# Reordering the PE stream of an attention loop, and loading the second tile's mask rows ahead

**Profiler page.** One profiled execution on the slowest core, in us unless ns is written; L12 is line 12 of the kernel. 1 busy time (PEld: TensorE's weight loads), 2 busy tenths in 40 slices (PEclk: granted clock), 3 DMA queues, 4 the chain that ended last, 5 costly groups with the idle time before them and its releaser, 6 DMA issues.

```text
span 1382.3 us, 19780 instructions
## 1 busy us (share of the span) xinstructions
PE 1367.2 (99%) x6720; PEld 1177.1 (85%) x6720; DVE 909.4 (66%) x1957; ACT 452.6 (33%) x702; POOL 197.1 (14%) x234
## 2 busy tenths in 40 slices
PE   9999999999999999999999999999999999999998
PEld 7887888888888888898989889898898989888887
DVE  7956767767777777466575647566475736367874
ACT  4522212121222235343343414234243425243331
POOL 3500111311211222011011110201102020200000
PEclk9999999999999999999999999999999999999999
DMA  5907467557546665372617134351335253553101
GB/s 182 257 18 194 133 173 192 152 141 205 162 137 194 178 227 193 115 213 53 206 17 228 24 80 155 54 206 31 105 124 138 99 146 107 138 160 106 46 16 61
DMA packets 114420, 185.47 MB, mean 134 GB/s; under 512 B 13776, under 2 KB 47568, under 8 KB 114336
## 3 DMA queue, kind: packets, MB, share of 16 engines
q1 hardware_dynamic: 98064, 153.43, 35.5%
q0 software_dynamic: 9760, 18.93, 6.9%
q10 hardware_dynamic: 6528, 12.22, 3.1%
HBM read 129.82 MB, written 55.77 MB: 134 GB/s over the span
## 4 chain that ended last, share of the span: by engine, by line
PE 82%; issue 8%; DVE 4%; DMA 3%; POOL 2%; ACT 1%; SPq 1%; POOLq 0%; DVEq 0%; ACTq 0%
PE bank L305 74%; PE bank L1035 5%; DMA owners<-owner,idx 2%; DMA turned<-p_moved 1%; POOL slots L683 1%; PE bank L1026 1%; DMA p_moved<-turned 1%; ACT sc L1203 1%; SPq L452 1%; PE bank L867 0%; POOL owners L685 0%; PE bank L791 0%; PE bank L745 0%; DVE fill L1594 0%; DVE pT_l L1450 0%
## 5 line engine op out<-in xcount | busy, mean ns | idle before, releaser
L1818 DVE TENSOR_TENSOR hid<-bank,hid 128x384 f32<-128x384 f32 (+1 forms) x80 | 46.8, 585 | 176.6 <-PE bank L305 176.3
L305 PE MATMUL bank<-dn_h,hT_h 128*128 128x512 f32 x320 | 125.8, 393 | 0.2 <-DVE hT_l L1450 0.2
L305 PE MATMUL bank<-dn_h,hT_l 128*128 128x512 f32 x320 | 125.8, 393 | 0.0
L305 PE MATMUL bank<-dn_l,hT_h 128*128 128x512 f32 x320 | 125.5, 392 | 0.0
L305 PE MATMUL bank<-xq_h,gate_h 128*128 128x384 f32 (+1 forms) x320 | 111.3, 348 | 0.1
L305 PE MATMUL bank<-xq_h,gate_l 128*128 128x384 f32 (+1 forms) x320 | 111.2, 347 | 0.0
L305 PE MATMUL bank<-xq_l,gate_h 128*128 128x384 f32 (+1 forms) x320 | 110.8, 346 | 0.0
L305 PE MATMUL bank<-xq_h,up_h 128*128 128x384 f32 (+1 forms) x320 | 110.7, 346 | 0.0
L305 PE MATMUL bank<-xq_h,up_l 128*128 128x384 f32 (+1 forms) x320 | 110.5, 345 | 0.0
L305 PE MATMUL bank<-xq_l,up_h 128*128 128x384 f32 (+1 forms) x320 | 110.4, 345 | 0.0
L1121 ACT ACTIVATE hT_h<-hid 128x384 fp32r<-128x384 f32 (+1 forms) x96 | 53.7, 561 | 164.5 <-DVE hid L1818 124.9
(11 more groups left out here) (277 smaller groups left out, 3294.8 us busy)
## 6 DMA issues: line engine op xcount, KB each, us to landing
sc<-in_adj_dram SPq DMA_DIRECT2D x32, 512.0 KB, 6.3
gate_raw<-in_L_ffn_Wg_dram SPq DMA_DIRECT2D x16, 1024.0 KB, 5.5
up_raw<-in_L_ffn_Wu_dram SPq DMA_DIRECT2D x16, 1024.0 KB, 10.1
dn_raw<-in_L_ffn_Wd_dram SPq DMA_DIRECT2D x16, 1024.0 KB, 12.5
p_moved<-turned SPq DMA_DIRECT2D x30, 512.0 KB, 3.0
turned<-p_moved SPq DMA_DIRECT2D x120, 128.0 KB, 6.0
x_t<-in_x_dram SPq DMA_DIRECT2D x24, 256.0 KB, 5.4
slots<-x2row ACTq DMA_DIRECT2D x12, 512.0 KB, 4.3
```

The costliest lines, as they stand in the source:

```text
L305: mm = pe.matmul(o, lhs(a, c), rhs(b, c), start=first and n == 1, stop=last and n == 3 * len(chunks))
L1818: dve.tensor_tensor(hid[:, c % 2, 0:w], bank[2 + c % 2][:, 0:w], hid[:, c % 2, 0:w], ALU.mult).then_inc(sem("hid"), 1)
```

**Old kernel.**

| what | before |
|---|---|
| time, median of 3 runs | 1385.81 us (1385.17 to 1385.91) |
| time of the profiled execution | 1383.97 us |
| its span | 1382.3 us |
| TensorE busy | 1367.2 us (99%), granted clock 0.999 in the mean |
| VectorE busy | 909.4 us (66%) |
| ScalarE busy | 452.6 us (33%) |
| GpSimd busy | 197.1 us (14%) |
| TensorE's waits for the normalised rows (L861), 0 to 620 us | 3.9 us, 6 times, longest 0.8 |
| TensorE's waits for `x2T` (L867), 0 to 620 us | 0.7 us, once |
| TensorE's waits for `pT_l` (L1450), 0 to 620 us | 2.5 us, 2 times, longest 2.1 |

**Reference program.**

```python
h = layernorm(x)
q, k, v = h @ W_q.T + b_q, h @ W_k.T + b_k, h @ W_v.T + b_v
z = (q @ k.T) * scale * adj
z = where(z == 0.0, -10000.0, z)
x = x + relu(softmax(z, axis=1) @ v)
f = layernorm(x)                       # the "normalised rows"
router = softmax(f @ Wr)               # the "logits" are f @ Wr; two experts are picked per row
x = x + shared(f) + routed_experts(f, router)
```

**Change tried.** In each step but the first and the last, the transposes of the normalised rows stand behind the third block of scores (before: the second), and the logits behind the fourth (before: the third); on ScalarE the copy of those transposes follows both halves of `pT_h` (before: it stood between them). The adjacency rows of tile 1 are loaded into a buffer of their own, `adj_second`, as soon as the last values are in PSUM, instead of into `sc` between the moves of tile 0. VectorE has an order of its own in step 0: all four masks of tile 1 come ahead of the low halves of tile 0.

```diff
--- before.py
+++ after.py
@@ -84,6 +84,8 @@
 
 
         turned = at("turned", 176 * K, [P, 2, BANKS, HALF * Q])
+
+        adj_second = at("adj_second", 168 * K, [P, T])
         fill = at("fill", 184 * K, [P, 512])
         y_f = at("y_f", 186 * K, [P, 2, 256])
         x_t = at("x_t", 188 * K, [P, 2, D])
@@ -424,13 +426,17 @@
                 wait(sp, "ln1_done", t - 3)
                 load_x(t)
 
-            def load_adj(i, h):
+            def load_adj(i, h, o=sc):
                 part = slice(HALF * P * h, HALF * P * (h + 1))
-                sp.dma_start(sc[:, part], rows(adj, i)[:, part]).then_inc(sem(f"adj_in{h}"), 16)
+                sp.dma_start(o[:, part], rows(adj, i)[:, part]).then_inc(sem(f"adj_in{h}"), 16)
 
             sp.wait_ge(sem("wv_turned"), DC)
             load_adj(0, 0)
             load_adj(0, 1)
+            sp.wait_ge(sem("v_ps"), NT)
+            for h in range(2):
+                sp.wait_ge(sem(f"adj_in{h}"), 16)
+                load_adj(1, h, adj_second)
 
             def fetch(i, b):
 
@@ -444,7 +450,8 @@
                 for h in range(2):
                     sp.wait_ge(sem("p_turned"), 2 * i + h + 1)
                     sp.dma_start(p_moved[h, :, :], turned[:, h, :, :].rearrange("p a f -> p (a f)")).then_inc(sem(f"p_half{h}"), 16)
-                    load_adj(i + 1, h)
+                    if not isinstance(i, int) or i > 0:
+                        load_adj(i + 1, h)
                 for h in range(2):
                     sp.wait_ge(sem(f"p_half{h}"), MOVED * i + 16)
                     by_bank = p_moved[h, :, :].rearrange("(i r) (a f) -> a r i f", i=BANKS, a=BANKS)
@@ -894,12 +901,12 @@
                 if prev and not (isinstance(i, int) and i == 1):
                     count_picks(i - 1)
                 scores(i + 1, 1 - b, 1)
+                scores(i + 1, 1 - b, 2)
                 if prev:
                     turn_normalised(i, b)
-                scores(i + 1, 1 - b, 2)
+                scores(i + 1, 1 - b, 3)
                 if prev:
                     route_logits(i)
-                scores(i + 1, 1 - b, 3)
                 if queries_follow(j, b):
                     queries(j + 1, 0)
                     queries(j + 1, 1)
@@ -1242,9 +1249,9 @@
                     pick_exp(i)
                     return
                 high(i, 0)
+                high(i, 1)
                 if prev:
                     keep_turned(i)
-                high(i, 1)
                 probabilities(i + 1, 1 - b)
                 if prev:
                     router_exp(i)
@@ -1582,8 +1589,9 @@
                 dve.wait_ge(sem("scores"), 4 * i + n + 1)
                 if n % 2 == 0:
                     wait(dve, f"adj_in{n // 2}", 16 * (i + 1))
-                part = sc[:, n * 512:(n + 1) * 512]
-                dve.scalar_tensor_tensor(out=part, in0=bank[n][:], scalar=s_q[:, bass.ds(i, 1)], in1=part, op0=ALU.add, op1=ALU.mult
+                part = slice(n * 512, (n + 1) * 512)
+                dve.scalar_tensor_tensor(out=sc[:, part], in0=bank[n][:], scalar=s_q[:, bass.ds(i, 1)],
+                                         in1=(adj_second if isinstance(i, int) and i == 1 else sc)[:, part], op0=ALU.add, op1=ALU.mult
                                          ).then_inc(sem("scored"), 1)
 
             def fill_zeros(i, b, n):
@@ -1727,8 +1735,28 @@
                     if counted:
                         take_counts(i - 1)
                     row_normalised(i, b)
+                if not prev:
+
+                    dve.wait_ge(sem("p_turned"), 2)
                 mask(i + 1, 1 - b, 0)
                 mask(i + 1, 1 - b, 1)
+                if not prev:
+
+                    fill_zeros(1, 1, 0)
+                    fill_zeros(1, 1, 1)
+                    mask(1, 1, 2)
+                    mask(1, 1, 3)
+                    dve.wait_ge(sem("scored"), 8)
+                    low(0, 0)
+                    fill_zeros(1, 1, 2)
+                    fill_zeros(1, 1, 3)
+                    row_max(1, 1)
+                    low(0, 1)
+                    scaled_queries(2, 0)
+                    turn_squares(1)
+                    queries_low(2, 0)
+                    queries(3, 1)
+                    return
                 if counted:
 
                     ranks(i - 1)
```

**Effect.** The edit saved 0.61% of the run time.

| what | before | after |
|---|---|---|
| time, median of 4 runs | 1385.66 us (1385.17 to 1385.91) | 1377.13 us (1376.79 to 1377.37) |
| ratio | | 0.9939, 95% interval 0.9921 to 0.9956 |
| time of the profiled execution | 1383.97 us | 1377.30 us |
| its span | 1382.3 us | 1375.6 us |
| TensorE busy, 90 to 505 us | 407.26 us | 412.40 us |

A forecast was written before the change was run, and what follows sets the result against it. TensorE, busy 99% of the span, was taken to bound the kernel; 4.5 us (step 0) + 3.4 (even steps from 4) + 0.9 (step 2) = 8.8 us off 1385.8 gave 1377.0 us, range 1374.0 to 1380.3 us.

The forecast's parts named there:

- Step 0: In step 0, TensorE's waits for probabilities (2.08 us) and queries (0.70 us) and the clock loss (1.7 us) go: 4.5 us.
- The steps up to 14: Even steps from 4 on regain 3.4 us from the wait for normalised rows; step 2 regains 0.9 us.
- one wait in step 2: In step 2, the single wait for x2T (0.7 us, 0.9 with its pipeline) goes too.
- The debit: In five of the six even steps, the later copy into x2T holds up the logits, costing about 0.4 us each.
- The credit: In six even steps from 4 on, the 0.9 us wait before the transposes of the normalised rows goes.
- odd steps: Odd steps of attention have no gap before the transposes and gain nothing.
- The way to a slower kernel: Moved probabilities' second half lands 2 us later, x2T delays logits 1.5 us in twelve loop steps: some 1394 us; slower 0.02.

**Why the prediction came out at the right time, and what it missed.**

**The main cause.** TensorE is busy 99% of the time, so the change could gain only what TensorE waited in attention, and what its clock lost behind a wait. It took 8.5 us off 1385.66 us. The larger part is the load of the second tile's adjacency rows ahead of time: with that and VectorE's order in step 0, but the old places of transposes and logits, the kernel took 1379.09 us, 6.1 us less than before. With the new places alone it took 1383.01 us, 2.2 us less. The two make 8.4 us, so by the medians they add up. By the spans of the profiled executions they give 5.3 and 0.1 us of 6.7: that of the new places alone was among its kernel's longer ones, 0.9 us above the median. Most of the larger part is the moment of the load: with the rows asked for late again, and all else as changed, the kernel took 4.2 us more.

**Step 0, forecast 4.5 us.** The prediction said that with the adjacency rows loaded ahead TensorE's wait for the probabilities, its wait for the queries and a stretch at a lower clock behind the first would all go. They did: step 1 started at 122.90 instead of 127.78 us, 4.9 us sooner. The reason was right too: with the adjacency rows asked for between the moves again, and all else as changed, the small transfers took 5.0 us to land (3.1 in the changed kernel), the wait was back at 2.64 us, and the kernel took 1381.32 us, 4.2 more than the change.

**The steps up to 14, forecast 4.3 us.** The prediction said that the wait for the normalised rows, priced at 0.9 us as in step 4, would go in six even steps, that the copy of their transposes, now behind the second half of the split probabilities, would bring 0.4 us back in five of them, and that one wait in step 2 would go. The transposes of the last probabilities, in step 14, started 10.46 us sooner (483.79 instead of 494.25 us), of which 4.9 us are step 0's: 5.6 us are left. The mechanism was right, the sizes were not. The debit was too large: in step 4 the logits came 0.3 us late, close to the forecast, but in all six steps together 0.8 us, where 2.0 were counted. The credit was a little too large: the wait that the profile of before shows was 0.70 to 0.77 us in five of the six steps, and only 0.24 us in step 14. Together the six steps gained 4.2 us where 3.4 were forecast, and step 2 gained 1.0 where 0.9 were. Step 1, an odd step from which nothing was expected, gained the other 0.4 us.

**Step 15, not in the forecast.** The prediction said that odd steps gain nothing and that the stages behind attention only start sooner. In fact 3.8 us of the 10.46 were given back on the way into the last step, 15: from the transposes of the last probabilities to those of step 15's normalised rows it took 14.55 us instead of 10.76. In step 14 the copy of the transposed rows now starts later by the measure of its step (10.16 us ahead of the transposes of the last probabilities, before 13.02 us); the store of them waits for it, the load of the shared expert's first tokens waits behind the store, and ScalarE, which before found those tokens ready, stood still 1.66 us for them. The router's picks stood behind the tokens on ScalarE and VectorE, so TensorE waited 1.62 us for the picks and 0.73 us for the probabilities, and then worked at 1.2 GHz for some 3.5 us. Two kernels show it from both ends. With the order of before put back in step 14 alone the kernel took 1374.78 us. With the picks put ahead of the tokens, and the copy as late as in the changed kernel, it took 1374.38 us. In both TensorE did not wait for the picks, and the profiled executions were 3.1 us shorter than that of the changed kernel. The Trainium skill ("TensorE: Matmul & The Clock Gate", section "Architectural detail: the array is 16× 32×32, not 1× 128×128") says "ACT/DVE are strict FIFO". The trace agrees: ScalarE had the exponentials of the router's logits at 482.1 us, but VectorE, which goes on from them, stood idle for 4.90 us until 484.8, split the tokens, and came to the picks only at 487.1.

**Why the sum held.** By the traces the terms are 4.9 + 5.6 - 3.8 = 6.7 us, and the spans differ by 6.7 us (1382.3 to 1375.6). The forecast was 8.8 us and the medians say 8.5. The prediction therefore came out right in part by luck: the loss that it missed was made up for by two terms that were too small, together 1.7 us, and by 1.7 us more because the profiled execution of before had been faster than the median of its kernel (that of after was 0.2 us slower than its own). What makes executions of before differ is not settled (see below).

**The way to a slower kernel.** The prediction named one, 18 us of loss, and priced it as a copy that comes late for the logits in every step of the loop. In the trace of the changed kernel it came 0.3 us late at most. The copy did come late for somebody else: not for TensorE's logits in the same step but for a load that is asked for in step 14, outside the loop, and what that cost fell into step 15.

**What to carry to other kernels.**

When an operation is moved back to give its input time, follow all the readers of what it makes, and the last steps above all: there the same result feeds a store, a load and an engine that works in order, and a short delay stops work that has nothing to do with it. In an engine's in-order stream, put what another engine waits for ahead of work whose input comes by DMA. A transfer that is needed soon should not be asked for together with a large one that is needed later: 1 MB of rows among eight transfers of 128 KB took their landing from 3.1 to 5.5 us.

**What the runs showed of the hardware.**

**The clock after a short wait.** In the changed kernel TensorE's granted clock was 0.86 over 490 to 502 us, behind waits of 1.62 and 0.73 us with two small matmuls between. With only the new places of transposes and logits it was 0.86 behind waits of 1.21 and 0.74 us. With everything changed but the adjacency rows asked for late it stayed at 1.00 behind 1.44 and 0.74 us. So nearly the same pattern of waits costs the clock in some executions and not in others. The windows of TensorE, 490 to 502 us, with the new order of transposes and logits alone and then with the adjacency rows late:

```profile
490.00:502.00 12.00, 10.05 (x45) 0.86 0.84 283
```

```profile
490.00:502.00 12.00, 9.82 (x50) 1.00 0.81 271
```

At the lower clock matmuls of 512 columns start 0.43 us apart, at the upper one 0.23 us. The Trainium skill ("TensorE: Matmul & The Clock Gate", section "Wait — 56ns, not 53.3ns?") gives 426.7 and 215.7 ns for them. The trace agrees with the first; the second it has at 227 ns (ten starts in a row from 485.13 to 487.17 us in step 15 of the changed kernel), and the measurement decides.

**Scatter.** The kernels in which TensorE waits for the probabilities in step 0 scatter more: before from 1383.39 to 1387.73 us in 19 runs, the one with only the new order of transposes and logits over 4.4 us in 10 runs, the one with the adjacency rows late over 5.8 us in 10. The four kernels without that wait stay within 0.6 to 1.1 us, but in 4 runs each, and the first 4 runs of before stayed within 0.7 us too. Why they scatter is open. A clock that falls behind the wait in some executions only would be a reason, but the mean clocks recorded with the runs do not bear it out as the only one: the 4 of the 19 runs of before at a mean clock of 1.000 took 1384.72 to 1386.08 us, the 9 at 0.999 took 1383.39 to 1386.18 us. The scatter is also why step 0 gained 6.1 us by the medians and 5.3 by the traces: the profiled execution of before was 1.3 us faster than the median of those 19 runs, that of the kernel with the step 0 edits 0.5 us faster than its own.
